# Flamingo block with a routed feed-forward part: expert first layers per batch, chosen by register for six of eight batches

### What is the reference?

```python
x = x + tanh(g_xattn) * attention(layernorm(x), ctx, ctx, ...)
h = layernorm(x)
text   = mean(abs(h[:, 38:, :]), axis=(1, 2));  vision = mean(abs(h[:, :38, :]), axis=(1, 2))
router_input = concatenate([h, text / (vision + 1e-8)], axis=-1)
gate_scores = softmax(router_input @ gate_w + gate_b)
top_val, top_idx = top_k(gate_scores, 2)
top_val = top_val / (sum(top_val) + 1e-8)
pre = einsum('bsd,edf->ebsf', h, w1) + b1
act = stack([tanh(pre[0]), gelu(pre[1]), silu(pre[2])])
expert_out = einsum('ebsf,efd->ebsd', act, w2) + b2
moe_out = sum over i of top_val[..., i] * expert_out[top_idx[:, 0, i], batch]
x = x + tanh(g_ffn) * moe_out
```

### What was edited?

Batches 0 and 1 run the first layers of all three experts, row by row (six tiles, `dense`), placed between the units of the drain and around the router; VectorE adds the bias, ScalarE applies the function. Batches 2 to 7 run their chosen two as pair items by register (12 tiles). All 16 items are then selected, transposed and split, and run through the second layer. The ratio sums of the router run before the second half of the gate products; the scores of token 0 are made as further rows of the same router chain, not by a matmul of the finished scores, and the ranking and weights are moved behind the picks. The first matrix of expert 0 is no longer loaded twice (28 chunks become 24). The drain is written out, with its order on each engine. The functions cut to their core:

```diff
 W_DVE = 2 * EC
-EXPERT_ORDER = ((0, 0), (0, 1), (1, 0), (0, 2), (1, 1), (1, 2), (0, 0))
+EXPERT_ORDER = ((0, 0), (0, 1), (0, 2), (1, 0), (1, 1), (1, 2))
+W_D = W_A + KVH * W_PER
 W_END = W_C + len(EXPERT_ORDER) * EC
-EXPERT_BLOCK = (0, 1, 2, 0, 3, 4, 5)
-FIRST = [(e, f) for e in range(NX) for f in range(EC)]
-SECOND = [(hf, slot, k) for hf in range(2) for slot in ((0, 1), (1, 0))[hf] for k in range(BH)]
-PAIRS = [(slot, BH + k) for hf, slot, k in SECOND if hf == 1]
+EXPERT_BLOCK = (0, 1, 4, 2, 3, 5)
+NDENSE = 2
+DENSE = [(b, e) for e in range(NX) for b in range(NDENSE)]
+ITEMS = ([(slot, b) for slot in range(2) for b in range(NDENSE)] +
+         [(1, b) for b in range(NDENSE, B)] + [(0, b) for b in range(NDENSE, B)])
+CHOSEN = 2 * NDENSE
 SLOT_EXPERTS = ((0, 1), (2, 1))
...
+            def dense(l, ready=None):
+
+                b, e = DENSE[l]
+                if b == 0:
+                    pe.wait_ge(w_lo, W_C + (e + 1) * EC)
                 if l < 2:
-                    pe.wait_ge(q_rot, UNITS)
+                    pe.wait_ge(h_lo, l + 1)
                 else:
-                    pe.wait_ge(f_act, l - 1)
-                project_tile(pe, qbank[l % 2], w1_at[e], f, xT, 0).then_inc(f1, 1)
-
-            groups(pe, unit)
-
+                    pe.wait_ge(d_z, l - 1)
+                project(pe, qbank[l % 2], lambda a, c: xT[a][:, b, c, :], lambda a, c: w1_at[e][a][:, c, :],
+                        ready=ready).then_inc(d_proj, 1)
 
             second_bank = [ybank[0], ybank[1], pbank, obank]
 
-            def second_tile(u):
-
-                hf, slot, k = SECOND[u]
-                j = u - B
-                if u == 0:
+            def second_tile(j):
+
+                slot, b = ITEMS[j]
+                if j == 0:
                     pe.wait_ge(w_lo, W_C + 5 * EC)
-                if u == BH:
-                    pe.wait_ge(w_lo, W_C + 6 * EC)
-                if hf == 1:
-                    pe.wait_ge(pair_lo, j + 1)
-                elif k == 0:
-                    pe.wait_ge((keep_lo, pick_lo)[slot], EC)
-                e = pe.value_load(pick_row[0:1, slot * B + hf * BH + k:slot * B + hf * BH + k + 1],
-                                  min_val=0, max_val=NX - 1)
-                if u < 2:
-                    pe.wait_ge(y_acc, UNITS - 1 + u)
-                elif u >= 4:
-                    pe.wait_ge(f_acc, u - 3)
-
-                def stationary(a, c):
-                    if hf == 1:
-                        return pair_at(j)[:, a, c * P:(c + 1) * P]
-                    return picked[slot][a][:, c, k * P:(k + 1) * P]
-
-                project(pe, second_bank[u % 4], stationary,
-                        lambda a, c: w2_all[:, bass.ds(e, 1), a, c * 512:(c + 1) * 512].rearrange(
-                            "p e n -> p (e n)")).then_inc(f2, 1)
+                if j == NDENSE:
+                    pe.wait_ge(w_lo, W_END)
+                pe.wait_ge(pair_lo, j + 1)
+                if j < 2:
+                    pe.wait_ge(y_acc, UNITS - 1 + j)
+                elif j >= 4:
+                    pe.wait_ge(f_acc, j - 3)
+                n = pe.value_load(pick_row[0:1, 2 + slot, b:b + 1], min_val=2, max_val=5)
+                project(pe, second_bank[j % 4], lambda a, c: pair_at(j)[:, a, c * P:(c + 1) * P],
+                        lambda a, c: big[:, bass.ds(n, 1), a, c * 512:(c + 1) * 512].rearrange(
+                            "p n k -> p (n k)")).then_inc(f2, 1)
 
             def pair_first(j):
 
-                slot, b = PAIRS[j]
-                at = 2 * B + slot * BH + b - BH
-                if j == 0:
+                slot, b = ITEMS[j]
+                if j == CHOSEN:
                     pe.wait_ge(picks_ok, 1)
-                n = pe.value_load(pick_row[0:1, at:at + 1], min_val=0, max_val=5)
-                if j == 0:
-                    pe.wait_ge(w_lo, W_C + 4 * EC)
                     pe.wait_ge(h_lo, B)
-                if j == BH:
-                    pe.wait_ge(w_lo, W_END)
-                if j < 2:
-                    pe.wait_ge(f_act, len(FIRST) - 1 + j)
+                n = pe.value_load(pick_row[0:1, slot, b:b + 1], min_val=0, max_val=4)
+                if j < CHOSEN + 2:
+                    pe.wait_ge(d_z, len(DENSE) - 1 + j - CHOSEN)
                 else:
-                    pe.wait_ge(f_z, 2 * (j - 1))
+                    pe.wait_ge(f_z, 2 * (j - CHOSEN - 1))
                 project(pe, qbank[j % 2], lambda a, c: xT[a][:, b, c, :],
                         lambda a, c: big[:, bass.ds(n, 1), a, c * 512:(c + 1) * 512].rearrange(
...
+            def ratio_sums():
+                pe.wait_ge(h_abs, B)
+                pe.wait_ge(h_lo, B - 1)
+                for k in range(2):
+                    mm = pe.matmul(sbank[:, 64 + B * k:64 + B * (k + 1)], sel[:, k, :], absum[:, :],
+                                   start=True, stop=True)
+                mm.then_inc(ratio_mm, 1)
+
             def router():
 
                 pe.wait_ge(fold_ok, 1)
                 pe.wait_ge(gate_in, 2)
-                pe.wait_ge(s_sum, UNITS)
+                pe.wait_ge(tok0_in, 1)
                 for b in range(B):
                     pe.matmul(sbank[:, 4 * b:4 * b + 4], gate_rows[b // BH][:, b % BH * P:(b % BH + 1) * P],
                               fold[:, :], start=True, stop=True)
-                pe.wait_ge(h_abs, B)
-                for k in range(2):
-                    mm = pe.matmul(sbank[:, 64 + B * k:64 + B * (k + 1)], sel[:, k, :], absum[:, :],
-                                   start=True, stop=True)
-                mm.then_inc(route_mm, 1)
-
-            def token0():
-                pe.wait_ge(tok0_in, 1)
...
-            h_transpose(B - 2)
-            first_layer(2)
-            h_transpose(B - 1)
-            first_layer(3)
+                pe.wait_ge(tok0_in, 2)
+                pe.matmul(sbank[:, 4 * B:8 * B], sel[0:8, 1, :], tok0.rearrange("p b e -> p (b e)"),
+                          start=True, stop=True).then_inc(route_mm, 1)
+
+            groups(pe, unit)
+            for b in range(4):
+                drain_unit(b)
+            dense(0)
+            drain_unit(4)
+            dense(1)
+            drain_unit(5)
+            h_transpose(4)
+            dense(2)
+            drain_unit(6)
+            h_transpose(5)
+            dense(3)
+            h_transpose(6)
+            h_transpose(7)
+            gate_products(0)
+            ratio_sums()
             gate_products(1)
-            for l in range(EC, NX * EC):
-                first_layer(l)
-                if l == EC:
-                    router()
-                if l == EC + 2:
-                    token0()
-            pair_first(0)
-            pair_first(1)
-            for u in range(B - 1):
-                second_tile(u)
+            dense(4, ready=lambda c: router() if c == 1 else None)
+            dense(5)
+            pair_first(4)
             pair_transpose(0)
-            second_tile(B - 1)
-            for j in range(2, B):
+            pair_first(5)
+            pair_transpose(1)
+            second_tile(0)
+            pair_transpose(2)
+            second_tile(1)
+            pair_transpose(3)
+            second_tile(2)
+            pair_transpose(4)
+            second_tile(3)
+            for j in range(CHOSEN + 2, 2 * B):
                 pair_first(j)
                 pair_transpose(j - 1)
-                second_tile(B + j - 2)
-            pair_transpose(B - 1)
+                second_tile(j - 2)
+            pair_transpose(2 * B - 1)
             second_tile(2 * B - 2)
             second_tile(2 * B - 1)
```

ScalarE after the drain, and the start of the drain:

```diff
+            drain_unit(0)
+            exponentials(UNITS - 5, 1, B)
+            drain_unit(1)
+            exponentials(UNITS - 4, 0, B)
+            norm_row(1, 0)
+            drain_unit(2)
+            exponentials(UNITS - 3, 1, B)
+            norm_row(1, 1)
+            h_hi_(0)
+            sum_abs(0)
+            drain_unit(3)
+            exponentials(UNITS - 2, 0, B)
+            h_hi_(1)
+            sum_abs(1)
+            w_expert_hi(W_D + 4)
+            drain_unit(4)
+            norm_row(1, 2)
+            norm_row(1, 3)
+            exponentials(UNITS - 1, 1, B)
+            dense_act(0)
+            h_hi_(2)
+            sum_abs(2)
+            w_expert_hi(W_D + 6)
...
+            w_expert_hi(W_D + 12)
             gate_copy(1)
-            w_expert_hi(n + 2)
-            first_act(4)
             act.wait_ge(score_exp_in, 1)
             act.activation(exps, logit, ACT.Exp).then_inc(score_exp, 1)
...
-            w_expert_hi(n + 4)
-            w_expert_hi(n + 5)
-            first_act(6)
-            w_expert_hi(n + 6)
-            first_act(7)
-            w_expert_hi(n + 7)
...
+                w_expert_hi(W_D + k)
             pair_hi_(0)
-            for j in range(2, B):
+            dense_act(4)
+            dense_act(5)
+            pair_hi_(1)
+            w_expert_hi(W_D + 16)
+            pair_act(4)
```

(192 more changed lines are left out.)

660 lines of the change are left out of this document (322 added, 338 removed).

### What did one profiled run look like?

How to read it: one execution, slowest core, us unless ns; L and a number is a source line. 1 busy time by engine, 2 the same in 40 slices (tenths; PEclk the granted TensorE clock), 3 DMA queues, 4 the chain that set the end, 5 groups by cost and what they waited for, 6 DMA issues and landing times.

```text
span 707.9 us, 11460 instructions
## 1 busy us (share of the span) xinstructions
PE 692.6 (98%) x3470; PEld 579.7 (82%) x3470; DVE 553.5 (78%) x930; ACT 363.5 (51%) x963; POOL 413.6 (58%) x353
## 2 busy tenths in 40 slices
PE   8999999999999999999999999999999898999998
PEld 6888887888888888888888888888888676788786
DVE  5788776887887888878878878888788994379785
ACT  5525624555555455455555554554555684770642
POOL 6689855666576666666666766666666641271200
PEclk9999999999999999999999999999999999999999
DMA  8997564321221221212222222213222241123101
GB/s 255 327 322 285 194 211 131 110 83 61 73 79 60 80 71 59 89 60 65 83 60 72 77 59 82 66 59 89 60 68 82 70 125 30 46 89 105 60 1 61
DMA packets 66543, 71.88 MB, mean 102 GB/s; under 512 B 8640, under 2 KB 42432, under 8 KB 66496
## 3 DMA queue, kind: packets, MB, share of 16 engines
q1 hardware_dynamic: 66112, 70.29, 31.0%
q0 software_dynamic: 384, 1.05, 0.4%
HBM read 52.45 MB, written 18.87 MB: 101 GB/s over the span
## 4 chain that ended last, share of the span: by engine, by line
PE 87%; DVE 5%; ACT 2%; DMA 2%; POOL 2%; issue 1%; SPq 0%; DVEq 0%; ACTq 0%; POOLq 0%
PE q L290 33%; PE y L280 28%; PE o L649 5%; PE s L596 5%; PE pt L498 4%; PE q L280 3%; PE s L598 2%; PE o L280 2%; PE pt L280 2%; PE s L280 1%; ACT prob L944 1%; DMA wraw<-in_L_xattn_Wv 1%; PE s L498 1%; DVE split L1223 1%; DMA rows<-ctx_t 1%
## 5 line engine op out<-in xcount | busy, mean ns | idle before, releaser
L290 PE MATMUL q<-xT_hi,big 128*128 128x512 f32 x608 | 206.2, 402 | 0.4 <-issue 0.4
L280 PE MATMUL y<-big,split 128*128 128x512 f32 (+1 forms) x824 | 200.5, 391 | 2.0 <-DVE split L1223 1.6
L280 PEld LDWEIGHTS y<-big,split 128*128 128x128 f32 x824 | 153.9, 188 | 35.2 <-DVE split L1223 2.8
L1173 POOL TENSOR_TENSOR roped<-rot 128x512 f32<-128x512 f32 x59 | 76.3, 1294 | 103.5 <-DVE rot L1247 103.5
L290 PEld LDWEIGHTS q<-xT_hi,big 128*128 128x128 f32 x608 | 114.2, 188 | 23.5 <-issue 0.6
L290 PE MATMUL q<-xT_lo,big 128*128 128x512 f32 x304 | 118.2, 389 | 0.0
L927 ACT ACTIVATE big<-roped 128x512 fp32r<-128x512 f32 x64 | 40.6, 635 | 143.7 <-POOL roped L1173 138.5
L944 ACT ACTIVATE prob<-scores,nmax 128x128 f32<-128x128 f32 x256 | 99.8, 391 | 19.2 <-DVE nmax L1355 19.2
L1189 POOL TENSOR_TENSOR prob<-prob,prec 128x512 f32<-128x512 f32 x64 | 66.7, 1042 | 51.3 <-DVE prec L1365 51.3
L1177 POOL TENSOR_TENSOR big<-roped,big 128x512 fp32r<-128x512 f32 x64 | 83.0, 1296 | 14.0 <-ACT big L927 14.0
L1165 POOL TENSOR_TENSOR big<-wraw,big 128x512 fp32r<-128x512 f32 x64 | 83.1, 1298 | 0.0
(11 more groups left out here) (201 smaller groups left out, 1215.5 us busy)
## 6 DMA issues: line engine op xcount, KB each, us to landing
wraw<-in_L_xattn_Wq SPq DMA_DIRECT2D x32, 256.0 KB, 2.9
wraw<-in_L_xattn_Wo SPq DMA_DIRECT2D x32, 256.0 KB, 2.7
kv<-k_scratch SPq DMA_DIRECT2D x64, 128.0 KB, 2.5
kv<-v_scratch SPq DMA_DIRECT2D x64, 128.0 KB, 2.7
wraw<-in_L_ffn_w SPq DMA_DIRECT2D x28, 256.0 KB, 2.9
v_scratch<-split SPq DMA_DIRECT2D x12, 512.0 KB, 3.9
k_scratch<-split SPq DMA_DIRECT2D x10, 512.0 KB, 3.9
k_scratch<-kv SPq DMA_DIRECT2D x6, 512.0 KB, 3.8
```

Of the source, the lines that this page charges most:

```text
L280: mm = pe.matmul(bank_[:, :], stationary(s, c), moving(m, c), start=(c == 0 and n == 0), stop=(c == EC - 1 and n == 2))
L290: mm = pe.matmul(bank_[:, :].rearrange("p (b t) -> p b t", b=BH), weights[s][:, c, h * P:(h + 1) * P], source[m][:, half * BH:(half + 1) * ...
L1173: pool.tensor_tensor(roped[:, :], rot[:, 0, :], rot[:, 1, :], ALU.add).then_inc(q_roped, 1)
```

### How fast was the old version?

| what | value |
|---|---|
| time, median of 3 runs | 711.92 us (711.67 to 712.79) |
| the profiled execution's own time | 709.64 us |
| its span | 707.9 us |
| PE busy | 692.6 us (98%) |
| DVE busy | 553.5 us (78%) |
| ACT busy | 363.5 us (51%) |
| POOL busy | 413.6 us (58%) |
| PE's share of the chain that ended last | 87% |
| granted TensorE clock | full in all 40 slices |

### What did the forecast say?

Behind the last q projection the kernel was taken as bound by TensorE, with small drain stalls. Terms -1.9 -3.3 +3 +3.2 gave +1.0 us, plus 0.3 for VectorE: 713.2 us, range 707.5 to 718.5.

### What happened to the run time?

| | before | after |
|---|---|---|
| median | 712.28 us | 716.87 us |
| lowest to highest | 711.18 to 714.47 | 715.77 to 719.81 |
| profiled execution, own time | 709.64 us | 719.81 us |
| its span | 707.9 us | 718.1 us |
| mean granted TensorE clock in it | 1.0 | 0.992 |

A forecast was written before the change was run, and what follows sets the result against it.

The forecast's parts named there:

- TensorE's work: First layers from 20 tiles to 18, -5.4 us; 16 items transposed instead of 8, +3.5; net -1.9 us.
- Drain: Behind the last q projection: first layers, ready per batch, start earlier and fill most of 3.8 us of waits, -3.3 us.
- Router and first items: Fewer first layers hide the router's choice; first pairs wait for functions, selections and splits in one queue each; +3 us.
- Pair loop: VectorE takes 7.06 us an item against TensorE's 5.93; about five items add 1.1 each, less 2.3 slack: +3.2 us.
- The forecast of +1.0 us: Whole change: -1.9 -3.3 +3 +3.2 = +1.0 us, before 0.3 more for VectorE.
- 0.3 for VectorE: In the drain: a fuller VectorE adds 0.3 us on top of the +1.0.
- the 6.2 forecast: The +3 us for router and first items and the +3.2 us for the pair loop, taken together.
- the two terms in which waits had been foreseen: The losses expected at the router and first items, +3 us, and in the pair loop, +3.2 us.

### Why the direction was right and the size too small

**Main cause.** The changed kernel is 4.6 us slower by the medians (716.87 against 712.28; by the interval of the ratio, 3.8 to 6.7 us) because it puts new waits into TensorE's last 160 us, and because TensorE's granted clock then falls to half more often. The waits, net of the saved work, cost 712.5 - 708.9 = 3.6 us by span times mean clock (3.9 against all 34 executions of the kernel before that ran later, beside the variants). The clock costs about 2 us, an estimate from its mean: 0.9955 in the changed kernel and 0.9984 in the kernel before, a difference of 0.0029 of 715 us. Together that is 1 us more than the medians say, but inside their interval; the kernel before took 712.28 us beside the changed one and 711.63 and 711.22 in the two later sets, from which its clock is taken.

The largest piece of the waits is shown by a run: with the 24 adds of the second bias shrunk to one column, the tail (from the drain's first output product to the last add) was 3.0 us shorter at full clock, out of the 3.8 by which it had grown. That the clock goes with one of the new waits is shown by runs too. In the changed kernel and the three variants of it that kept TensorE's wait of 1.5 to 1.7 us for the last low parts of the second matrices, the mean clock was 0.9956 over 31 executions. In the three in which that wait was removed or filled it was 0.9983 over 23, that of the kernel before (0.9984 over 34, the same in both sets). Within the first of the two later sets alone it was 0.9960 over six executions with the wait, against 0.9983.

Step by step:

- **TensorE's work, forecast -1.9 us** (two first layers fewer, eight sets of four transposes more): right: counted in the two timelines and priced at 2.72 us a tile and 0.44 four transposes, the work fell by 1.9 us.
- **Drain, forecast -3.3 us** (first layers per batch fill its waits): wrong, and this is the step that failed most. The drain lost 0.7 us beyond the work added to it, and the stretch behind it 0.3. The first layers went between the last units: the first of them starts at 577.66 us, when TensorE has already stood six waits of the drain, 3.0 us together. The new order also made VectorE stand 0.36 and 1.03 us for a power on GpSimd, ahead of the low part that TensorE needed; with three small operations moved behind that low part the tail was 1.5 us shorter. The wait for the last normalised row grew from 1.9 to 2.5 us, since GpSimd split a weight chunk ahead of that row's power. With the power moved ahead it was 1.8, and what held the row then was its negated mean, behind a low part in VectorE's order.
- **Router and first items, forecast +3 us**: right in size, wrong in place. The choice was ready in time: VectorE needed 3.1 us from the router's products to the mask, not 5, as these lines of the changed kernel's VectorE timeline show:

```profile
616.82 0.20 DVE L1538 TENSOR_TENSOR scores<-scores,s 128x48 f32<-128x48 f32 x1 [2.15 <-PE s L784]
...
618.34 0.78 DVE L1538 TENSOR_TENSOR scores<-scores 128x48 f32<-128x48 f32 x5
...
619.73 0.17 DVE L1603 CAST s<-scores 128x16 int32<-128x16 f32 x1
```

  GpSimd was idle there, so no small operation was stretched as in the kernel before, where two took 1.23 us beside its splits of weight chunks. The first items cost the time: 0.65 us for a low part and 1.71 us for weight chunks whose copies stood behind the functions in ScalarE's queue. From the first second-layer tile to the fourth it took 13.87 us, 1.72 of them lost to half clock, for 9.6 us of work. With the copies moved ahead it took 11.36 us at full clock, so only 0.8 us came from that order; 1.8 us stayed, behind three waits of 0.22 to 0.27 us.
- **Pair loop, forecast +3.2 us** (VectorE over TensorE's 5.93 us an item, on five items less some slack): right as a mechanism, and near in size. VectorE started its two adds five times 6.83 to 7.05 us apart, and three of TensorE's tiles came late for it, 6.82 to 6.85 us apart. Without the bias they came 5.93 us apart, and the tail was 3.0 us shorter. In the kernel before VectorE had three such periods, and of them only one came out at TensorE, as 0.39 us:

```profile
677.16 3.02 PE L280 MATMUL pt<-big,split 128*128 x12
...
683.48 3.01 PE L280 MATMUL o<-big,split 128*128 x12
```

  These two are 6.32 us apart, the other tiles 5.93. So the net of this step is some 2.3 to 2.6 us. It would be 0.8 less if the gap at the first register-picked tile of the old loop (6.69 us from tile to tile, no releaser named) is counted to it.
- **The clock, not in the sum: about +2 us.** The prediction took the full clock of the trace before as given for the new one. In the changed kernel's profile the clock stood at half three times: behind the wait for the row, behind the router's small matmuls, and behind the wait for weight chunks, 1.72 us lost each time. With idle time at two of the three places filled by matmuls that nobody read, the tile behind one took 2.99 us instead of 4.49, and the mean clock was 0.9986, not 0.9955. The median was 715.46 us, a ratio of 1.0056 instead of 1.0074, which is too small a step to be sure of. The Trainium skill, page "TensorE: Matmul & The Clock Gate", part 1 on the clock gate, says that the clock is passed at half or full rate, 1.2 or 2.4 GHz, by how busy TensorE has been recently. These traces agree in the two levels: the granted clock was 0.50 within a half-clock stretch and 1.00 outside.

The forecast of +1.0 us with 0.3 for VectorE came out as 3.6 us at full clock and 4.6 by the medians. Two errors carry the difference: the drain gave back nothing (4.3 us from the forecast), and the clock was left out (2 us). The first items and the loop together lost 4.7 us beyond the work added there, not the 6.2 forecast, which offsets part of it. Had the drain given back what was forecast, the changed kernel would have come out some 0.5 us faster at full clock (3.8 us more in the tail, less 4.3). So the right direction owes as much to this miss, and to the clock, as to the two terms in which waits had been foreseen.

Left open: how much of the 4.7 us from the first register-picked tile on is due to the chain of splits alone was not run by itself; only part of the drain's loss was taken back by a run; and why the clock fell in some executions and not in others of the same kernel is not shown.

### What carries over to other kernels?

In a kernel in which TensorE is busy almost throughout (97% here), price a new wait at more than its idle time: here an item that waited 0.42 us came 0.90 us late, and the wait of 1.5 to 1.7 us was followed by 1.72 us lost to half clock in three of the four profiles that have it. When work is moved "into the gaps", check which engine's in-order queue ends each gap: one small operation that stands for another engine ahead of what TensorE needs undoes the fill. Compare executions by span times mean clock before judging a move of one or two microseconds: moving three small operations in the drain gained 1.5 us in the tail and nothing in the median.

### What did the runs show of the hardware?

- A half-clock stretch costs 1.68 to 1.72 us each time, in all five traces that have one. In front of each stood a wait of 1.5 to 2.5 us or the router's burst of small matmuls (1.9 us), inside otherwise dense work. The same burst, and waits of 1.9, 1.8 and even 2.5 us, left the clock full in three other profiles. Over the 34 later executions of the kernel before, a change of 0.001 in mean clock went with 0.67 us of span (a fitted line).
- A VectorE operation on 128 x 1 elements took 1.23 and 1.24 us, not 0.16, when GpSimd ran a 128 x 512 subtraction from just before its start (580.21 and 588.65 us, against 580.28 and 588.71). The Trainium skill, page "SBUF — State Buffer", section "SBUF: two separate sides", says that VectorE and GpSimd share one pair of ports as an exclusive lock, which for a VectorE operation with two SBUF inputs and a GpSimd operation that reads SBUF is held for the whole instruction of the one that starts first. These two operations have two such inputs and agree with it: they end at 581.51 and 589.95 us, just behind the first of the two GpSimd subtractions of 1.26 us each.
- In the pair loop tanh and gelu ran back to back in 0.60 us steps with no table load between them, while gelu and silu had one of 1.28 us. ScalarE's timeline of the changed kernel, one item of each kind:

```profile
677.46 0.63 ACT L1037 ACTIVATE rows<-rows 128x512 f32<-128x512 f32 x1 [2.15 <-DVE rows L1618]
678.11 1.28 ACT L1037 ACT_TABLE_LOAD   x1
679.40 0.63 ACT L1037 ACTIVATE rope<-rope 128x512 f32<-128x512 f32 x1
...
684.30 0.63 ACT L1037 ACTIVATE roped<-roped 128x512 f32<-128x512 f32 x1 [2.15 <-DVE roped L1618]
684.90 0.63 ACT L1037 ACTIVATE rot<-rot 128x512 f32<-128x512 f32 x1
```

  VectorE, which waits for the second function, then needs 5.50 us an item of tanh and gelu with its bias adds (683.58 to 689.08), inside TensorE's 5.93, and 6.84 us an item of gelu and silu (676.74 to 683.58).
